# A message-passing layer on a graph: 24 tiles of source rows fetched early, an edge network over 128 rows of TensorE, minima spread by a matmul

**Trace summary.** The page is one execution under the profiler, slowest core; times in us unless marked ns, Lnnn a source line. Parts: engine busy times, 40 slices in busy tenths (PEclk is TensorE's granted clock), DMA queues, the critical chain, the costliest instruction groups (busy, mean ns, idle before and its releaser), DMA issues.

```text
span 825.2 us, 16769 instructions
## 1 busy us (share of the span) xinstructions
PE 646.0 (78%) x5900; PEld 546.0 (66%) x5900; DVE 349.2 (42%) x1126; ACT 184.0 (22%) x357; POOL 404.4 (49%) x434
## 2 busy tenths in 40 slices
PE   7656877877887797798688879768668976977877
PEld 7535666766776686677577668657556865766767
DVE  7412444433443444444344344435434434533534
ACT  4611112212211212212221221222112222212210
POOL 2374555544644644554464464455445554545510
PEclk8755555555555555555655555565655556555555
DMA  9621111111211211211121121111111211111100
GB/s 285 174 72 43 49 52 49 48 49 54 57 43 49 62 43 48 59 45 48 53 59 41 48 66 38 52 53 48 48 52 48 56 52 44 52 52 52 51 24 12
DMA packets 38783, 48.10 MB, mean 58 GB/s; under 512 B 9908, under 2 KB 31443, under 8 KB 38379
## 3 DMA queue, kind: packets, MB, share of 16 engines
q0 software_dynamic: 20160, 34.33, 15.6%
q1 hardware_dynamic: 18193, 13.46, 5.6%
q10 hardware_dynamic: 410, 0.07, 0.1%
HBM read 40.67 MB, written 4.00 MB: 54 GB/s over the span
## 4 chain that ended last, share of the span: by engine, by line
PE 59%; another core or an unknown queue 16%; issue 12%; DVE 7%; DVEq 2%; ACT 0%
PE ps L701 20%; PE ps L691 14%; PE ps L682 7%; PE ps L696 7%; PE ps L733 3%; DVE agg L592 3%; PE ps L697 3%; DVE P L555 2%; PE ps L726 2%; PE ps L731 1%; PE ps L727 1%; PE ps L673 1%; DVE M L535 1%; DVEq L577 1%
## 5 line engine op out<-in xcount | busy, mean ns | idle before, releaser
L463 POOL DMA_INDIRECT gath<-table,src_sb x416 | 395.9, 952 | 357.4 <-DVE P L555 250.5
L701 PE MATMUL ps<-S,P 128*64 128x32 f32 x2496 | 296.0, 289 | 75.9 <-issue 75.6
L701 PEld LDWEIGHTS ps<-S,P 128*64 128x64 f32 x2496 | 274.7, 218 | 84.3 <-issue 83.8
L696 PE MATMUL ps<-S,P 128*64 128x48 f32 x832 | 181.0, 317 | 52.8 <-DVE agg L592 49.3
L696 PEld LDWEIGHTS ps<-S,P 128*64 128x64 f32 x832 | 122.3, 206 | 99.1 <-DVE agg L592 57.4
L691 PE MATMUL ps<-fc_sb,hid 64*128 64x192 f32 x832 | 175.9, 551 | 8.9 <-issue 8.3
L697 PE MATMUL ps<-S,P 128*64 128x16 f32 x832 | 148.9, 256 | 6.3 <-issue 6.3
L496 ACT ACTIVATE hid<-ps,fb_sb 128x256 f32<-128x256 f32 x104 | 49.3, 474 | 451.8 <-PE ps L682 300.4
L691 PEld LDWEIGHTS ps<-fc_sb,hid 64*128 64x128 f32 x832 | 118.8, 309 | 42.8 <-issue 41.5
L550 DVE TENSOR_TENSOR P<-ps,gath 128x512 f32<-128x512 f32 x103 | 71.0, 690 | 166.2 <-PE ps L691 61.1
L697 PEld LDWEIGHTS ps<-S,P 128*64 128x64 f32 x832 | 136.6, 223 | 2.0 <-issue 1.7
(11 more groups left out here) (90 smaller groups left out, 269.2 us busy)
## 6 DMA issues: line engine op xcount, KB each, us to landing
gath<-table,src_sb POOLq DMA_INDIRECT x416
agg<-zeros SPq DMA_DIRECT2D x3, 1024.0 KB, 13.0
emb<-emb_t SPq DMA_DIRECT2D x104, 24.0 KB
out<-res SPq DMA_DIRECT2D x24, 78.1 KB
x_sb<-x SPq DMA_DIRECT2D x5, 350.0 KB
table<-prod SPq DMA_DIRECT2D x3, 420.0 KB
sh_sb<-sh_t SPq DMA_DIRECT2D x1, 840.0 KB, 8.7
table<-prod SPq DMA_DIRECT2D x1, 280.0 KB
```

Source lines behind the costliest of these rows:

```text
L463: nc.gpsimd.indirect_dma_start(gath[:, u, j, :], None, table, bass.IndirectOffsetOnAxis(ap=src_sb[:, t:t + 1], axis=0)).then_inc(landed, 16)
L696: nc.tensor.matmul(oj[0:64, :, 0:3], pj[:, 64:128], sj[:, :, 1:4], start=True, stop=True)
L701: ins = nc.tensor.matmul(oj[64:128, :, c:4:3 - c], pj[:, lo:lo + 64], sj[:, :, 0:2 + c:1 + c], start=(c == 0), stop=(c == NC - 1), skip_gr ...
```

**Starting point.**

| what | value |
|---|---|
| median of three runs | 826.01 us (824.0 to 826.83) |
| the profiled execution | 826.94 us, span 825.2 us |
| mean granted TensorE clock | 0.54 of full speed |
| TensorE, matmuls | busy 646.0 us (78%), 5900 instructions |
| VectorE | busy 349.2 us (42%) |
| ScalarE | busy 184.0 us (22%) |
| GpSimd | busy 404.4 us (49%); 416 indirect DMAs of 952 ns |
| chain that ended last | TensorE 59%, another core or an unknown queue 16%, issue 12%, VectorE 7% |

**Task.**

```python
h = jnp.maximum(_layernorm(x, axis=-1), 0.0)            # x: 3125 x 160
s, v = h[:, :64], h[:, 64:].reshape(n, 32, 3)
xs = s @ W1_s / sqrt(64); xv = einsum('nmc,mk->nkc', v, W1_v) / sqrt(32)
w = silu(edge_embed @ fc_w1 + fc_b1) @ fc_w2 + fc_b2    # 53125 edges: 8 -> 64 -> 192
xs_e, xv_e = xs[src], xv[src]
m0_a = w_ss * xs_e * sh0[:, None]                       # and m0_b, m1_a, m1_b alike
agg = segment_sum(concatenate([m0_a, m0_b, m1_a, m1_b]), dst) / sqrt(0.5)
out_s, out_v = agg_s @ W2_s / sqrt(96) + s @ Wsc_s / 8, ...
return x + h + concatenate([silu(out_s[:, :64]), out_v * silu(out_s[:, 64:96])])
```

**Patch.** Three things change. First, one of the 16 edge tiles of a round (in 24 of the 26 rounds) is no longer fetched from the table: its raw rows of x are fetched in the node stage by 24 indirect DMAs, normalised (moments partly in the node stage, partly in the pass), and in the pass transposed and multiplied by the input weights on TensorE. Second, the edge network runs as one matmul in the first layer (128 rows, of which 16 hold data and the others zeros, 256 columns) and as two in the second (128 rows, weights in two blocks with zeros beside them, 384 columns), where it was two and four. Third, the tiles' smallest destinations reach all partitions by a matmul with ones on a diagonal layout instead of by a round trip through HBM. The clearing of the sums is dealt out anew (8192 columns by DMA, the others by ScalarE, none by GpSimd).

```diff
-ZEROS, ZERO_DMA, ZERO_POOL = 2048, 6144, 9300
+ZEROS, ZERO_DMA = 2048, 8192
+RAW_FROM = 2
+NR = NI - RAW_FROM
+RG = 6
+HEAD_RAW = 2
...
-        fc1_sb = sb("fc1_sb", [32 + 2 * NB, 2 * HID])
-        emb = sb("emb", [32 + 2 * NB, SLOTS, TE])
+        fc1_sb = sb("fc1_sb", [128, 2 * HID])
+        emb = sb("emb", [128, SLOTS, 2 * TE])
-        fc2_sb = sb("fc2_sb", [2 * HID, WN])
+        fc2_sb = sb("fc2_sb", [2 * HID, 2, WN])
...
-            (fc1_sb[g:g + NB, 0:HID], fc1) for g in (0, 32)] + [(fc1_sb[g + NB:g + 2 * NB, HID:], fc1) for g in (0, 32)] + [
-            (fb1_sb[0:HID, :], fb1), (fb1_sb[HID:, :], fb1), (fc2_sb[0:HID, :], fc2), (fc2_sb[HID:, :], fc2),
+            (fc1_sb[0:NB, 0:HID], fc1), (fc1_sb[NB:2 * NB, HID:], fc1),
+            (fb1_sb[0:HID, :], fb1), (fb1_sb[HID:, :], fb1), (fc2_sb[0:HID, 0, :], fc2), (fc2_sb[HID:, 1, :], fc2),
...
+                sp.dma_start(src_sb[:, :], src_t).then_inc(s_src, 16)
...
-                pool.wait_ge(s_mm, 1)
-                nc.gpsimd.dma_start(dmin_d, dmin[:, :]).then_inc(s_mmout, 16)
-                nc.gpsimd.dma_start(spread_d, spread[:, :]).then_inc(s_mmout, 16)
-                pool.wait_ge(s_mmout, 32)
-                flat = dmin_d.rearrange("q t -> (q t)").unsqueeze(0)
-                nc.gpsimd.dma_start(minb[:, :], flat.broadcast_to([128, NT])).then_inc(s_mmb, 16)
...
-                nc.gpsimd.memset(agg[:, ZERO_DMA:ZERO_POOL], 0.0).then_inc(s_agg, 1)
+                pool.wait_ge(s_src, 16)
+                for r in range(NR):
+                    t = (RAW_FROM + r) * SLOTS * QT + SLOTS * QT - 1
+                    nc.gpsimd.indirect_dma_start(
+                        raw[:, r, :], None, x,
+                        bass.IndirectOffsetOnAxis(ap=src_sb[:, t:t + 1], axis=0)).then_inc(s_raw[r // RG], 16)
...
+                nc.scalar.copy(emb[:, :, :], zero[:, 0:1].unsqueeze(2).broadcast_to([128, SLOTS, 2 * TE]))
...
+                    nc.vector.tensor_tensor(diag[:, :, :], dmin[:, :].unsqueeze(1).broadcast_to([NQ, NQ, QT]),
+                                            ident[0:NQ, 0:NQ].unsqueeze(2).broadcast_to([NQ, NQ, QT]), ALU.mult)
...
+                    if t == MINB_AT:
+                        pe.wait_ge(s_ones, 1)
+                        pe.wait_ge(s_mm, 1)
+                        nc.tensor.matmul(minb_ps, ones[:, :], diag.rearrange("p q t -> p (q t)"),
+                                         start=True, stop=True).then_inc(s_minb, 1)
...
-                        for j in range(QT):
+                        raw_tile = u == SLOTS - 1 and q // SLOTS >= RAW_FROM
+                        for j in range(QT - raw_tile):
...
+                        with_raw = not (isinstance(i, int) and i < RAW_FROM)
+                        if with_raw and u == 1:
+                            ins = nc.scalar.copy(hrT[:, :, :], rawT_ps)
+                        if with_raw and u == 2:
+
+                            act.wait_ge(p_prod, q - 2)
+                            ins = nc.scalar.copy(gath[:, SLOTS - 1, QT - 1, :], raw_ps)
+                        ins.then_inc(p_hid, 1)
...
+                    def raw_rows(i):
+
+                        r = i - RAW_FROM
+                        nc.vector.tensor_tensor(hr[:, :], raw_flat[:, bass.ds(r * D, D)],
+                                                raw_mean[:, bass.ds(r, 1)].broadcast_to([128, D]),
+                                                ALU.subtract).then_inc(p_rsub, 1)
+                        dve.wait_ge(p_rsub, r + 1)
+                        nc.vector.scalar_tensor_tensor(hr[:, :], hr[:, :], 0.0,
+                                                       raw_rstd[:, bass.ds(r, 1)].broadcast_to([128, D]),
+                                                       ALU.max, ALU.mult).then_inc(p_rh, 1)
...
-                        for g in range(2):
-                            r = slice(32 * g, 32 * g + 2 * NB)
-                            ins = nc.tensor.matmul(hid_ps(g), fc1_sb[r, :], emb[r, u, :], start=True, stop=True)
+                        ins = nc.tensor.matmul(hid_ps, fc1_sb[:, :], emb[:, u, :], start=True, stop=True)
+                        if with_raw and u == 1:
+                            nc.tensor.transpose(rawT_ps[0:S0, 0, :], hr[:, 0:S0], ident[:, :])
+                            ins = nc.tensor.transpose(rawT_ps[:, 1, :], hr[:, S0:D], ident[:, :])
+                        if with_raw and u == 2:
+                            nc.tensor.matmul(raw_ps[:, 0:S0], hrT[0:S0, 0, :], w_s[0:S0, 0:S0], start=True, stop=True)
+                            ins = nc.tensor.matmul(raw_ps[:, S0:D], hrT[:, 1, :], w_tab[:, 0:VD], start=True, stop=True)
                         ins.then_inc(p_hidps, 1)
...
                         for g in range(2):
-                            for h in range(2):
-                                r = slice(HID * h, HID * h + HID)
-                                ins = nc.tensor.matmul(w_ps(u)[:, 2 * h + g, 0:WN], hid[r, u % 2, g, :], fc2_sb[r, :],
-                                                       start=False, stop=True, skip_group_check=True)
+                            ins = nc.tensor.matmul(w_ps(u)[:, 2 * g:2 * g + 2, 0:WN], hid[:, u % 2, g, :], fc2_sb[:, :, :],
+                                                   start=False, stop=True, skip_group_check=True)
                         ins.then_inc(p_w, 1)
```

More of the change, by code:

```diff
@@ L85, in build @@
         ps = ctx.enter_context(nc.psum_tensor("ps", [128, 8, 512], F32))
+        ident = sb("ident", [128, 128])
+        w_tab = sb("w_tab", [VD, 128])
+        eps = sb("eps", [128, 1])
+        raw_flat = sb("raw", [128, NR * D])
+        raw = raw_flat.rearrange("p (r d) -> p r d", d=D)
+        raw_stats = sb("raw_stats", [128, NR, 6])
+        raw_mv = sb("raw_mv", [128, NR, 2])
+        raw_mean = sb("raw_mean", [128, NR])
+        raw_rstd = sb("raw_rstd", [128, NR])
         table = nc.dram_tensor("table", [N, D], F32, kind="Internal").ap()
-        dmin_d = nc.dram_tensor("dmin_d", [NQ, QT], F32, kind="Internal").ap()
-        spread_d = nc.dram_tensor("spread_d", [NQ, QT], F32, kind="Internal").ap()
         agg_v = agg[:, 0:N * AC].rearrange("p (n c) -> p n c", c=AC)
@@ L123, in build @@
         early = sbt("early", [NQ, QT])
-        spreadrow = sbt("spreadrow", [1, NT])
+        most = sbt("most", [NQ, 1])
         widest = sbt("widest", [1, 1])
         s_x = [sem(f"s_x{g}") for g in range(NG)]
+        s_raw = [sem(f"s_raw{g}") for g in range(NR // RG)]
+        s_src, s_rstat, s_rmv, s_rstd2, s_rinv = (sem("s_" + n) for n in ("src", "rstat", "rmv", "rstd2", "rinv"))
         s_idx, s_dq, s_wn, s_wo, s_oz = (sem("s_" + n) for n in ("idx", "dq", "wn", "wo", "oz"))
@@ L133, in build @@
             sem("s_" + n) for n in ("prod", "sb", "tabw", "own", "scaled", "dve"))
-        s_mm, s_mmout, s_mmb, s_spread = (sem("s_" + n) for n in ("mm", "mmout", "mmb", "spread"))
+        s_mm, s_minb, s_row, s_base, s_spread, s_ones = (
+            sem("s_" + n) for n in ("mm", "minb", "row", "base", "spread", "ones"))
         node_loads = [
@@ L241, in std, with raw_std @@
                     sl = slice(g * G, g * G + G)
-                    nc.scalar.activation(rstd[:, sl], meanvar[:, sl, 1], ACT.Sqrt, bias=eps[:, 0:1]).then_inc(s_std, 1)
+                    nc.scalar.activation(rstd[:, sl], meanvar[:, sl, 1], ACT.Sqrt, bias=eps[0:NTN, 0:1]).then_inc(s_std, 1)
+                def raw_std(g):
+                    act.wait_ge(s_rmv, g + 1)
+                    sl = slice(g * RG, g * RG + RG)
+                    nc.scalar.activation(raw_rstd[:, sl], raw_mv[:, sl, 1], ACT.Sqrt, bias=eps[:, 0:1]).then_inc(s_rstd2, 1)
                 std(0)
@@ L252, in _ @@
                     products(k)
-                clear(ZERO_POOL, (N + WIN) * AC)
+                clear(ZERO_DMA, (N + WIN) * AC)
+                for g in range(HEAD_RAW):
+                    raw_std(g)
                 act.wait_ge(s_cact, 1)
@@ L300, in minima @@
                                                  ALU.is_gt, ALU.mult))
-                    nc.vector.tensor_tensor(spread[:, :], spread[:, :], early[:, :], ALU.add).then_inc(s_mm, 1)
+                    link(nc.vector.tensor_tensor(spread[:, :], spread[:, :], early[:, :], ALU.add))
+                    nc.vector.tensor_tensor(diag[:, :, :], dmin[:, :].unsqueeze(1).broadcast_to([NQ, NQ, QT]),
+                                            ident[0:NQ, 0:NQ].unsqueeze(2).broadcast_to([NQ, NQ, QT]), ALU.mult)
+                    nc.vector.tensor_reduce(most[:, :], spread[:, :], AX.X, ALU.max).then_inc(s_mm, 1)
                 def output_weights():
@@ L309, in output_weights, with raw_moments, raw_scale, passes_needed @@
                         nc.vector.tensor_scalar_mul(ap, ap, k)
-                def windows():
[L312 to L317, removed]
+                def raw_moments(g):
+                    dve.wait_ge(s_raw[g], 16 * RG)
+                    for r in range(g * RG, g * RG + RG):
```

(99 more changed lines are left out.)

40 lines of the change are left out of this document (20 added, 20 removed).

**Effect.** Change in run time: +3.7%.

The kernel after takes 859.15 us (median of ten runs, 847.66 to 873.15), the kernel before 825.0 us (817.37 to 827.82): the medians differ by 34 us. Over the undisturbed runs of each alone the ratio is 1.037 (95% interval 1.031 to 1.042), slower.

The account below looks back on a forecast made before the run. TensorE, mostly at half clock, was taken to bound the pass: 4.4 us a round added, 8.2 us taken off by the clock, so 3.8 us less, about 90 us over 24 rounds; node stage plus 5 us: 740 us, range 640 to 890.

Parts of the forecast that it names:

- TensorE bounds the pass: Pass: rounds start 29.2 us apart; apart from a 6.23 us wait, the chain is TensorE or what it feeds, mostly at half clock.
- a fixed wait at the loop's edge: Pass, between rounds: 6.23 us of the 29.2 us a round that no engine of the profile releases, kept in the forecast round.
- The full clock for about 60% of TensorE's work: Pass: longer streams over all rows leave fewer gaps, taking 8.2 us off 27.4 us a round; 25.4 us with the wait.
- The second layer costs 0.66 us more a block at half clock, the first nothing: Pass, edge network: four 384-column pieces take 2.24 us against 1.58 us, first layer stays 0.75 us; 2.7 us more a round.
- About 1.7 us of TensorE a round for the raw tiles: Pass: two transposes and two products for the fetched rows add about 1.7 us, part of 4.4 us a round at half clock.
- The saved fetch is not what the chain waits for: Pass: the gather saved by the raw tiles is not what the chain waits for; no time was credited for it.
- 5 us for the node stage: Node stage: about 3 MB more moved (24 tiles of rows, more zeros), less a DMA round trip; 5 us added.
- The strongest way to the other side: Pass: zero rows don't raise the clock, it stays at half, 24 rounds of 4.4 us give about 930 us; slower 0.29.

**Why the prediction was wrong.**

The forecast was 740 us: about 90 us off the pass, because the full clock would shorten TensorE's work and TensorE bounds the pass, and 5 us added by the node stage. The kernel takes 859 us against 825 us. The step that failed is that TensorE bounds the pass. It does not, and so the clock that was gained did not shorten it: with the new network and without the raw tiles the pass took 758 us, before 759 us.

**The main cause of the slowdown is the raw tiles.** With them undone, and all else of the change kept, the kernel took 821 us (ratio to the kernel before 0.991, 95% interval 0.987 to 0.996). Their cost has two parts. First, 24 indirect DMAs in a row on GpSimd, from 4 to 34 us, held up the other engines of the node stage: the fetches from the table began at 61.7 us, with the raw tiles undone at 36.6 us, and at 40.9 us where the same bytes came by four plain DMAs (844 us in all, so 15 us of the time are due to this run of fetches). Second, in the pass, a raw tile's work costs more than the fetch that it saves: with 15 fetches a round the pass took 737 us without that work and 779 us with it, and with all 16 fetches and no raw tiles 758 us.

Point by point:

- *TensorE bounds the pass, beside a fixed wait at the loop's edge of 6.23 us a round.* This step failed. The wait is not one of the loop's edge. In the kernel before, VectorE stood still for over 3 us 40 times between 120 and 780 us, and each time it went on 0.8 to 2.2 us after a run of four or eight unbroken fetches had ended; with the raw tiles undone such stops fall in all four steps of a round. With the pass's fetches made by plain DMAs the waits were gone, and the passes of the kernels before and after took 373 and 440 us instead of 759 and 785 us. Not all of that gain comes from the fetches holding up other engines: 416 fetches of GpSimd, one each 1.25 us, are 520 us by themselves, 147 us more than the 373 us.
- *The full clock for about 60% of TensorE's work, and so 3.8 us less a round.* The clock did rise, to 0.72 of full speed over 120 to 780 us, from 0.53, but nothing of it was gained. With the raw tiles undone TensorE was busy 71 us less than before in those 660 us, and the pass took 757.6 us, before 758.8 us. VectorE stood idle as long as before (379 us before, 382 us so); those of its waits that no engine of the profile releases grew from 162.5 to 235.1 us, and over the whole pass the runs of eight unbroken fetches from 24 to 33. That a faster TensorE frees the slots for fetched rows sooner, so that the fetches close up and hold the engines longer, fits these numbers; it was not tested by itself.
- *The second layer costs 0.66 us more a block at half clock, the first nothing.* Too small: four pieces took 2.61 us where eight had taken 1.58 us, and the first layer 1.02 us instead of 0.73 us, 1.3 us a block in all. The slope was taken from matmuls that differ in more than their columns. It mattered little, since TensorE did not set the pace. The Trainium skill, "TensorE: Matmul & The Clock Gate", section "Why this matters for your kernels", has matmuls of few rows in distinct row groups run at the same time; the trace agrees, since one layer's eight pieces in two row halves took 1.58 us and four over all rows 2.61 us.
- *About 1.7 us of TensorE a round for the raw tiles.* The size was right: the two products took 0.62 + 0.67 us at half clock and the two transposes 0.42 us, all at half clock, 1.71 us together, and the work of the raw tiles cost 42 us of pass, 1.74 us a round. Whether TensorE's own time makes up this cost, or the chain with VectorE and ScalarE in which these instructions stand, was not separated.
- *The saved fetch is not what the chain waits for.* Wrong: one of 16 fetches a round left out was worth 20.5 us over the pass.
- *5 us for the node stage.* The first fetch came 24.6 us later. Bytes were counted, and what is theirs is of that size at most: with the same bytes by plain DMAs the first fetch came 4.3 us later than with the raw tiles undone, and TensorE was busy throughout from 20 to 28 us at 390 to 414 GB/s. The other 20.8 us came from the run of 24 indirect DMAs. What the run of fetches does to other engines was to be read in the trace of the kernel before: there too, GpSimd's first 24 fetches of the pass ran from 37 to 67 us without a break and VectorE stood still for 12.6 us, until 71.3 us.
- *The strongest way to the other side was zero rows that don't raise the clock.* The network with the zero rows does raise it (0.54 with the old network, 0.71 with the new one, raw tiles in both), and the kernel is slower for another reason. The old network too had a clock of 0.98 once the pass's fetches were plain. The Trainium skill, "TensorE: Matmul & The Clock Gate", section "HAM oscillation — how this bites in real kernels", tells of waits between bursts that throw the clock back to half; the traces agree: in the passes without stops it stood at 1.00 from 100 to 400 us, and it changed between 0.5 and 0.8 from slice to slice of the kernel after.

What stays open: what exactly a run of fetches holds back in the other engines, and which trait of the fetches does it. It is not semaphore updates alone, since in the kernel before TensorE also idled for 56.6 us before matmuls that wait for nothing. The plain DMAs that replaced them differ in the issuing engine, in being plain, in their number (one a block for three or four), in how many semaphore updates they send, and in reading consecutive rows. These were not separated, nor this holding from GpSimd's own pace of 1.25 us a fetch. The Trainium skill, "DMA: Bandwidth & Descriptors", section "SWDGE vs HWDGE vs iDMA", says that GpSimd's descriptors are computed by software and written to rings in SBUF while SyncE's are made by hardware; no run here shows whether that is the reason. The third part of the change, the minima spread by a matmul, was not timed alone; together with the new network it came to 821 us against 826 us.

**What to carry to other kernels.**

When several engines go on at the same instant after an idle time that none of them explains, look for what ended just before it on an engine that none of them waits for; here it was a run of indirect DMAs. An engine's busy share does not tell that it bounds a stage: replace the suspected transfer by one of the same size and another kind, and see whether the stage shrinks. Before a fetch is traded for computing, leave it out without the computing: here that gave 20.5 us, and the computing cost twice as much.

**What was unexpected of the hardware.**

An unbroken run of indirect DMAs from GpSimd (one each 1.25 us, 0.95 us of it busy) holds up engines that don't use their data. An instruction of VectorE that waited for its own predecessor started 1.36 us late, ScalarE started 4.0 us after the end (as modelled) of the matmul that it waited for, and in a run of 24 TensorE stood still for up to 11.7 us. In the kernel before, every one of the 40 stops of VectorE over 3 us (3.0 to 8.4 us each, 120 to 780 us) ended 0.8 to 2.2 us after a run of four or eight. Engines were held that waited for nothing, too: TensorE idled 75 times, up to 1.8 us each, before scatter matmuls with no wait in the program. When the pass's fetches became plain DMAs of SyncE, the kernel after went from 859 to 526 us and the kernel before from 825 to 434 us; a part of that is GpSimd's pace of 1.25 us a fetch. Plain transfers of 390 to 414 GB/s, from 20 to 28 us of the kernel whose raw rows came by plain DMAs, left TensorE busy for all of those 8 us.
